# Graph attention layer: SyncE fetches one tile in a hundred row by row, GpSimd gathers the other ninety-nine

## The chip, the core and the metric

The kernel runs on one core of one Trainium2 chip. The time is the device time of one execution in microseconds. The core has TensorE (matmuls), VectorE, ScalarE, GpSimd (called POOL in the profile) and SyncE (SP), each with its own instruction stream, and sixteen DMA engines that move data between HBM and the on-chip memory (SBUF, 128 partitions). The engines wait for each other by semaphores. A DMA that is issued by SyncE or ScalarE has its descriptors made by hardware; GpSimd's indirect gathers have theirs made by GpSimd itself.

## What is computed

A graph attention layer on 12500 nodes and 400000 edges that are sorted by their target node. The node features are layer-normalized, cut off below at 0 and multiplied by a matrix of the node's type. The rest goes edge by edge:

```python
x_i = xl[dst]
x_j = xl[src]
alpha = _lrelu(jnp.concatenate([x_i, x_j, ete, eae], axis=-1) @ att_w)
amax = jax.ops.segment_max(alpha, dst, num_segments=N)
alpha = jnp.exp(alpha - amax[dst])
denom = jax.ops.segment_sum(alpha, dst, num_segments=N)
alpha = alpha / (denom[dst] + 1e-16)
msg = jnp.concatenate([x_j, eae], axis=-1) @ lin_w * alpha
out = jax.ops.segment_sum(msg, dst, num_segments=N)
```

What matters here is `x_j = xl[src]`: for each edge a row of a node table is needed, in an order that is known only at run time.

## The kernel before

**The table.** A prologue computes a table of 12544 rows with 34 numbers each (the projected features and two scores) and writes it to HBM as `table_dram`. The edges are laid out as 128 partitions of 3125 consecutive edges. A tile is one edge per partition (128 edges), a chunk is 25 tiles. There are 125 chunks, 25 turns of a loop over five chunks (`U = 5`, the slot of a chunk within a turn is `u`); each of the five slots has its own buffers `gath[u]`, `meta_sb[u]`, `attr_sb[u]` and so on.

**Three ways to one row.** Of the 25 tiles of a chunk the last five are looked up by TensorE: VectorE makes one-hot matrices (`sel_a`, `sel_b`, L1174), TensorE multiplies them with the table in SBUF (L888, L890), and VectorE reduces the result into `gath` (L1198, the function `take`). The other 20 tiles are gathered by GpSimd from `table_dram`, one indirect DMA per tile with the node numbers in `meta_sb` (`gather_chunk`, L623). The gathers of a chunk are issued in five groups of four; each group waits for a point that VectorE reaches two chunks earlier.

**VectorE** waits for `gathered[u]` and for the takes, adds the gathered rows to the edge part of the messages (L1280), forms the scores, a running maximum and two running sums by scans (L1254), and signals `sums_ready`. At the end of a chunk it makes the one-hot matrix of the target nodes two chunks ahead (L1219) from `hib_sb`, digits of the node numbers.

**SyncE** loads the inputs of the loop. In each chunk it waits for `sums_ready` of that chunk and then issues nine transfers (L522 to L530): five for the digits `hib_sb` of the chunk three ahead (L436), and one each for `meta_sb`, the selection codes (L440, L442) and `attr_sb` of the chunk five ahead (L446). It does so in 24 turns of a loop, for the chunks 0 to 119, and then issues two more digit loads. Everything on SyncE is in program order.

**ScalarE** takes exponentials, copies the sums into `rows` and stores them. After the last chunk a closing part joins the partial sums of the partitions and gathers the last rows of each node.

Of the kernel before, what the change touches and what calls it, by code (L numbers as in the profile page):

```python
# [5 lines left out]
N_NODES = 12500  # L6
# [8 lines left out]
P = 128  # L15
# [3 lines left out]
T = 25  # L19
CHUNKS = EPP // T  # L20
U = 5
ITERS = CHUNKS // U
# [15 lines left out]
TS_OF = (5, 5, 5, 5, 5)  # L38
TS = max(TS_OF)
TS_A = 3  # L40
TS_LAST = 5
SEL = CHUNKS * TS
SELECTED = ITERS * sum(TS_OF) - TS_OF[-1] + TS_LAST


def turns(n):
    return tuple(n * k // 5 for k in range(6))

# [23 lines left out]
MB = N7 * N_NODE_TYPES  # L72


def gnn_kernel(nc, x, meta, dst_rows, dst_tmajor, type_tmajor, sel_src, row_edges, row_last, edge_attr_t, node_type,
               hetero_wT, hetero_bT, edge_type_emb, edge_attr_w, att_w, lin_w, out):
    fp32, bf16, i32 = mybir.dt.float32, mybir.dt.bfloat16, mybir.dt.int32
    fp32r, fp16 = mybir.dt.float32r, mybir.dt.float16
    ALU, ACT, AX = mybir.AluOpType, mybir.ActivationFunctionType, mybir.AxisListType
    ds = bass.ds  # L80


    table_dram = nc.dram_tensor("table_dram", (N_PAD, YW), fp32, kind="Internal").ap()
# [12 lines left out]
    with ctx:  # L96
        def sb(name, shape, dt=fp32):
            return ctx.enter_context(nc.sbuf_tensor(name, shape, dt))
# [4 lines left out]
        def sb_at(name, shape, dt, place):  # L103

            return nc.alloc_sbuf_tensor_at(name, shape, dt, offset=place)

        def sem(name):
            return ctx.enter_context(nc.semaphore(name))
# [62 lines left out]
        hi_f = sb("hi_f", [P, EPP])  # L171
# [10 lines left out]
        gath = []  # L182
# [33 lines left out]
        slot_at = BPC * (P + NPP) // 2 + 1  # L216
# [5 lines left out]
        slot_place = hm_place + 4 * NG * (TS - TS_A) * ROW  # L222
        slot_a = sb_at("slot_a", [P, TS_A, ROW], fp32r, -(-slot_place // 32) * 32)
        slot_b = sb_at("slot_b", [P, TS - TS_A, ROW], fp32r, -(-(slot_place + 4 * TS_A * ROW) // 32) * 32 + 32)
        slot_pen = sb("slot_pen", [P, VW, GN], fp32r)

        table_group = [table[:, g * GN:(g + 1) * GN, 0:VW].rearrange("p n f -> p f n") for g in range(NG)]
# [130 lines left out]
        attr_in = [sem(f"attr_in{u}") for u in range(U)]  # L358
        hib_in = [sem(f"hib_in{u}") for u in range(U)]
        gathered = [sem(f"gathered{u}") for u in range(U)]  # L360
        stored = [sem(f"stored{u}") for u in range(U)]
        attr_mm = sem("attr_mm")
        eae_scaled = sem("eae_scaled")
# [50 lines left out]
        def count(n):  # L414

            return n + 1
# [5 lines left out]
        def start_at_one(eng, *sems):  # L422
            for s in sems:
                eng.sem_inc(s, 1)
# [6 lines left out]

        @block.sync
        def _(sp):
            def load_hib(c, u):
                for k, (n, at) in enumerate(zip(DIGITS, DIGIT_AT)):
                    sp.dma_start(hib_sb[HIB_OF[u]][at:at + n, :], digit_dram[k, ds(c, 1), :].rearrange("a e -> (a e)")  # L436
                                 .partition_broadcast(n)).then_inc(hib_in[u], 16)
# [7 lines left out]
            def load_attr(c, u):  # L445
                sp.dma_start(attr_sb[u][:], edge_attr_t[:, ds(c, 1), :].rearrange("k a m -> k (a m)")).then_inc(  # L446
                    attr_in[u], 16)


            first = slice(*LN_PIECES[0])  # L450
# [20 lines left out]
            for g in range(G):  # L471
                k = slice(g * F_EDGE, (g + 1) * F_EDGE)
# [46 lines left out]
            for u in range(1, U):  # L519
                load_code(u, u)  # L520
            sp.dma_start(dst_row[:], dst_rows).then_inc(rows_in, 16)
            with sp.Fori(0, ITERS - 1) as i:  # L522
                for u in range(U):
                    c = i * U + u
                    sp.wait_ge(sums_ready, count(c + 1))
                    load_hib(c + HIB_AHEAD, (u + HIB_AHEAD) % U)
                    sp.dma_start(meta_sb[u][:], meta[:, ds(c + U, 1), :].rearrange("p a m -> p (a m)")).then_inc(
                        meta_in[u], 16)
                    load_code(c + U, u)
                    load_attr(c + U, u)  # L530
            for c in range(CHUNKS - U, CHUNKS - HIB_AHEAD):
                sp.wait_ge(sums_ready, count(c + 1))
                load_hib(c + HIB_AHEAD, (c + HIB_AHEAD) % U)
# [23 lines left out]
        def _(pool):  # L557
# [23 lines left out]
            group, node, row, scaled = sel_tmp  # L581
# [46 lines left out]
                gather_chunk(0, u, u < AHEAD, T - TS_OF[u])  # L628
            with pool.Fori(1, ITERS - 1) as i:
                for u in range(U):  # L630
                    gather_chunk(i, u, False, T - TS_OF[u])
            for u in range(U):
                gather_chunk(ITERS - 1, u, False, T - (TS_OF[u] if u < U - 1 else TS_LAST))

            flag = is_unsorted(pool)
            for u in range(U):
# [371 lines left out]
        def _(dve):  # L1008
# [250 lines left out]
            def chunk(i, u, at, final):  # L1259
                c = i * U + u  # L1260
                front = c + 1
                after = (i if u < U - 1 else i + 1, (u + 1) % U)
                later = (i if u < U - 2 else i + 1, (u + 2) % U)
                last_front = isinstance(i, int) and c + 2 >= CHUNKS
                takes = TS_LAST if isinstance(i, int) and c + 2 == CHUNKS else TS_OF[after[1]]

                if final:
                    dve.wait_ge(falls_mm, 1)
                    done(v.tensor_scalar(unsorted[:], ps_misc[:, 0, 0:1], 1.0, None, ALU.min))
                    v.tensor_copy(unsorted_i[:], unsorted[:]).then_inc(unsorted_ready, 1)  # L1270
                sum_signs(c)
                if final:
                    dve.wait_ge(gathered[u], 16 * ((T - TS_OF[u]) * ITERS + TS_OF[u] - TS_LAST))
                    dve.wait_ge(sel_read, count(SELECTED))
                else:
                    dve.wait_ge(gathered[u], (i + 1) * (16 * (T - TS_OF[u])))
                    dve.wait_ge(sel_read, count(selected(i, u) + TS_OF[u]))
                dve.wait_ge(msg_mm, count(c + 1))
                for part_of_it, tiles in msg_parts:
                    last = v.tensor_tensor(part_of_it, gath[u][:, tiles, 0:VW], part_of_it, ALU.add)  # L1280
                last.then_inc(msg_added, 1)
                step(v.tensor_copy(mrun[:, 0:1], mrun[:, T:T + 1]))
                if not final:
                    if takes > TS_A:
                        select_rest(*after)
                    take(*after, 0)

                dve.wait_ge(msg_added, count(c + 1))
                dve.wait_ge(picked, count((c + 1) * PICKS))
                for part_of_it, tiles in msg_parts:  # L1290
                    last = v.tensor_tensor(alpha[:, tiles], part_of_it[:, :, F_IN], dscore[:, tiles], ALU.add)
                k = step(last)
                need(k, at)
                k = step(v.scalar_tensor_tensor(alpha[:], alpha[:], SLOPE, alpha[:], ALU.mult, ALU.max))
                need(k, at)
                k = step(v.tensor_tensor_scan(mrun[:, 1:T + 1], pen[:], alpha[:], mrun[:, 0:1], ALU.add, ALU.max))
                if not final:
                    place(0, *after, at)
                need(k, at)
                k = step(v.tensor_tensor(args[:, 1, :], mrun[:, 0:T], pen[:], ALU.add))  # L1300
                v.tensor_tensor(args[:, 0, :], alpha[:], mrun[:, 1:T + 1], ALU.subtract)
                need(k, at)
                v.tensor_tensor(args[:, 1, :], args[:, 1, :], mrun[:, 1:T + 1], ALU.subtract).then_inc(  # L1303
                    args_ready, 1)
                if not final:
                    for n in range(1, 4):
                        place(n, *after, at)
                    picks(front, 0)
                    picks(front, 1)

                dve.wait_ge(sums_ready, count(c))
                k_half = step(scan_half(0, c, u, at))
                if not final:
                    take(*after, 1)
                need(k_half, at)
                scan_half(1, c, u, at).then_inc(sums_ready, 1)
                if not final:
                    picks(front, 2)
                    attr_act(front)
                    if takes > 2:  # L1320
                        take(*after, 2)
                    picks(front, 3)
                    if not last_front:
                        select_first(*later)
                    if takes > 5:
                        take(*after, 3)
                    picks(front, 4)
                    if takes > 3:
                        take(*after, takes - 2)
                    picks(front, 5)  # L1330
                    picks(front, 6)
                    if not last_front:
                        dst_onehot(*later)
                    penalties(after[1], at)
                    if takes > 3:
                        take(*after, takes - 1)
# [330 lines left out]
```

## Time and profile before

| | |
|---|---|
| median of three runs | 3364.27 us (3363.03 to 3402.62) |
| profiled execution | 3359.11 us, its span 3356.9 us |
| busy | TensorE 90%, VectorE 88%, GpSimd 74%, ScalarE 27% of the span |
| GpSimd's gathers (L623) | 2500, 2366.8 us |
| DMA | 287.58 MB, mean 86 GB/s |
| mean granted clock of TensorE | 0.968 of full speed |

The span is the time from the first to the last instruction of the profiled execution. Engine shares are averages over the span. A row of the page with an `x` count groups like instructions; "issue" as the reason of an idle time means that the engine waited for nothing that the profile shows.

### The profile page before, as it was taken

The page shows a single profiled execution, that of the slowest core. Times are in us where ns is not written, and L with a number is a line of the kernel's source. Part 1 is how long each engine was busy: PE and PEld are TensorE (multiplying, and loading weights), DVE is VectorE, ACT ScalarE, POOL GpSimd, SP SyncE. Part 2 cuts the span into 40 slices and gives each one's busy share as a digit, 9 for nine tenths or more (in the row PEclk, how much of TensorE's full clock was granted, in tenths as well). Part 3 has the DMA queues.
Part 4 walks back from the last instruction along what each step waited for, and adds up shares of the span by engine and source line. Part 5 has one row for each costly group of instructions (what it writes and reads, how often), then busy time and mean ns, then how long its engine had stood idle before and what let it go on. Part 6 is the DMA issues. An engine that isn't in the chain of part 4 may idle for free.

```text
span 3356.9 us, 66615 instructions
## 1 busy us (share of the span) xinstructions
PE 3034.6 (90%) x21526; PEld 2581.3 (77%) x21526; DVE 2951.4 (88%) x7259; ACT 896.6 (27%) x2095; POOL 2489.4 (74%) x2630
## 2 busy tenths in 40 slices
PE   7999999999999999999999999999999999999910
PEld 5788888877878888878878878878888888888710
DVE  9889999988989989989889898899889898998836
ACT  4222232322322322222223223223222232232200
POOL 4777777777777777777777777777777777777756
PEclk8999999999999999999999999999999999999965
DMA  5233333333333333333333333333333333334523
GB/s 194 70 76 93 74 94 74 90 78 74 93 75 74 93 74 78 90 74 88 80 74 90 78 74 93 75 74 94 74 76 92 74 83 85 74 89 110 123 76 81
DMA packets 186497, 287.58 MB, mean 86 GB/s; under 512 B 73986, under 2 KB 141274, under 8 KB 185500
## 3 DMA queue, kind: packets, MB, share of 16 engines
q1 hardware_dynamic: 77084, 165.53, 16.2%
q0 software_dynamic: 84768, 52.50, 13.6%
q10 hardware_dynamic: 24288, 64.79, 5.4%
q8 instruction: 224, 3.67, 0.5%
q14 instruction: 133, 1.09, 0.1%
HBM read 210.11 MB, written 72.48 MB: 84 GB/s over the span
## 4 chain that ended last, share of the span: by engine, by line
POOL 31%; PE 26%; DVE 22%; issue 18%; DMA 3%; POOLq 0%; DVEq 0%; ACT 0%; SPq 0%; ACTq 0%
POOL gath L623 28%; PE ps_misc L888 20%; DVE sel_a L1174 8%; PE ps_pick L902 3%; DVE gath L1198 2%; DVE sel_b L1174 2%; DMA gath<-table_dram,meta 2%; DVE dscore L1206 2%; PE ps_misc L890 1%; PE ps_attr L912 1%; DVE slot_a L1180 1%; POOL hib L665 1%; DVE ps_msg L1280 1%; DVE ps_misc L1245 1%; POOL node_buf L665 1%
## 5 line engine op out<-in xcount | busy, mean ns | idle before, releaser
L623 POOL DMA_INDIRECT gath<-table_dram,meta x2500 | 2366.8, 947 | 792.7 <-issue 746.1
L888 PE MATMUL ps_misc<-parts,sel_a 128*128 128x462 f32 x5250 | 1217.1, 383 | 85.9 <-DVE gath L1198 85.9
L888 PEld LDWEIGHTS ps_misc<-parts,sel_a 128*128 128x128 f32 x5250 | 973.5, 191 | 204.9 <-DVE gath L1198 103.6
L888 PE MATMUL ps_misc<-parts,sel_b 128*128 128x462 f32 x3500 | 805.2, 381 | 28.2 <-DVE gath L1198 24.8
L888 PEld LDWEIGHTS ps_misc<-parts,sel_b 128*128 128x128 f32 x3500 | 644.0, 189 | 117.4 <-DVE gath L1198 44.4
L902 PE MATMUL ps_pick<-s_dst,onehot 122*128 122x128 bf16 x9375 | 652.5, 220 | 51.7 <-issue 22.8
L902 PEld LDWEIGHTS ps_pick<-s_dst,onehot 122*128 122x128 bf16 x9375 | 539.6, 98 | 198.2 <-issue 152.2
L1198 DVE TENSOR_REDUCE gath<-ps_misc 128x33 f32<-128x462 f32 x625 | 392.0, 627 | 154.2 <-PE ps_misc L890 154.1
L1206 DVE TENSOR_REDUCE dscore<-ps_pick 128x4 f32<-128x512 f32 x875 | 521.2, 618 | 3.0 <-PE ps_pick L902 3.0
L775 ACT ACTIVATE wts<-args 128x50 f32<-128x50 f32 x125 | 30.8, 246 | 1685.7 <-DVE args L1303 1685.7
L1174 DVE TENSOR_SCALAR sel_a<-dst_f,part_group 128x384 fp32r<-128x384 f16 x875 | 465.3, 603 | 0.0
L788 ACT COPY rows<-sums 128x825 f32<-128x825 f32 x125 | 231.1, 1849 | 501.8 <-DVE sums L1254 501.8
L1174 DVE TENSOR_SCALAR sel_b<-dst_f,part_group 128x256 fp32r<-128x256 f16 x875 | 272.3, 380 | 0.0
L1254 DVE TENSOR_TENSOR_SCAN sums<-keep,ps_misc 128x416 f32<-128x416 f32 x250 | 261.8, 1047 | 9.3 <-ACT keep L782 0.3
L765 ACT ACTIVATE hi_f<-half,hic 128x128 bf16<-128x128 f32 x625 | 243.5, 390 | 77.6 <-ACT rows L788 77.6
L1219 DVE TENSOR_SCALAR onehot<-hib,row_code 122x3200 bf16<-122x3200 bf16 x125 | 232.2, 1857 | 0.0
L767 ACT ACTIVATE hi_f<-half,loc 128x98 bf16<-128x98 f32 x625 | 226.3, 362 | 0.0
L1280 DVE TENSOR_TENSOR ps_msg<-gath,ps_msg 128x495 f32<-128x495 f32 x250 | 135.8, 589 | 80.2 <-DMA gath<-table_dram,meta 73.1
L923 PE MATMUL ps_msg<-msg_w,node_buf 80*128 80x165 f32 x1250 | 202.4, 309 | 0.0
L923 PEld LDWEIGHTS ps_msg<-msg_w,node_buf 80*128 80x128 f32 x1250 | 177.7, 190 | 0.0
L1245 DVE TENSOR_TENSOR ps_misc<-ps_msg,wts 128x240 f32<-128x240 f32 x500 | 158.9, 363 | 0.2 <-ACT wts L775 0.2
L912 PE MATMUL ps_attr<-attr,attr_w 80*80 80x320 f32 x500 | 155.1, 432 | 0.0
(244 smaller groups left out, 1866.1 us busy)
## 6 DMA issues: line engine op xcount, KB each, us to landing
hib<-digit_dram SPq DMA_DIRECT2D x125, 612.5 KB
rows_dram<-rows ACTq DMA_DIRECT2D x125, 437.5 KB
gath<-table_dram,meta POOLq DMA_INDIRECT x2500
attr<-edge_attr_t_in SPq DMA_DIRECT2D x125, 200.0 KB
dst_f<-sel_code_dram SPq DMA_DIRECT2D x125, 160.0 KB
hib<-digit_dram SPq DMA_DIRECT2D x250, 50.0 KB
rows_dram<-no_rows ACTq DMA_DIRECT2D x1, 8575.0 KB, 42.9
hib<-digit_dram SPq DMA_DIRECT2D x250, 25.0 KB
```

What stands on the lines that cost most here:

```text
L623: nc.gpsimd.indirect_dma_start(gath[u][:, t, :], None, table_dram, bass.IndirectOffsetOnAxis(ap=meta_sb[u][:, t:t + 1], axis=0)).then_inc( ...
L765: nc.scalar.activation(sign_hi[:, t, :], half128[:], ACT.Sign, bias=hic[u][:, t:t + 1], scale=-1.0)
L767: last = nc.scalar.activation(sign_lo[:, t, :], half128[:, 0:NPP], ACT.Sign, bias=loc[u][:, t:t + 1], scale=-1.0)
L788: nc.scalar.copy(rows[u][:, :, 0:VW], sums[:, :, 1:T + 1].rearrange("p f t -> p t f")).then_inc(rows_sums, 1)
L888: nc.tensor.matmul(ps_sel, rows_of[:, g, at, 0:P], parts[:, k, g, :], start=(g == 0 and k == 0), stop=False)
L902: last = nc.tensor.matmul(ps_pick[:, g % 2, j * LO:(j + 1) * LO], onehot[0:KD, t, 0:P], s_dst[0:KD, k, :], start=(k == 0), stop=(k == 2))
L923: last = nc.tensor.matmul(ps_msg[:, g // 3, g % 3 * G * VW:(g % 3 + 1) * G * VW], eae_flat[:, g * P:(g + 1) * P], msg_w[:], start=True, st ...
L1174: v.tensor_scalar(rows_of[:, g, :, 0:P], code_sb[u][:, edges], part_group[:, g:g + 1], None, ALU.is_equal)
L1198: v.tensor_reduce(gath[u][:, T - 1 - j, 0:VW], ps_sel.rearrange("p (f n) -> p f n", n=GN), AX.X, ALU.max).then_inc(sel_read, 1)
L1206: v.tensor_reduce(dscore[:, tiles], ps_pick[:, g % 2, 0:n * LO].rearrange("p (t m) -> p t m", m=LO), AX.X, ALU.max).then_inc(picked, 1)
L1219: v.tensor_scalar(onehot[0:KD, :, 0:P], hib_sb[HIB_OF[u]][0:KD, :], row_code[0:KD, :], None, ALU.is_equal).then_inc(onehot_ready, 1)
L1254: return v.tensor_tensor_scan(sums[:, f0:f1, :].rearrange("p f t -> p (f t)"), keep[:, f0:f1, :].rearrange("p f t -> p (f t)"), terms[:, 0 ...
```

## The change

In every turn but the first, the 20th tile of the first chunk (`ROW_T` = 19) is no longer gathered by GpSimd. SyncE fetches it for the next turn: in the first slot of a turn it loads the tile's 128 node numbers from a new input `row_src` into one partition of SBUF. Then, in four of the five slots, after that slot's nine transfers, it reads 32 of the numbers into registers, four at a time, and issues for each a transfer of one table row from `table_dram` into one partition of `gath[0]`. VectorE waits before the addition of the first chunk for one gather less and for the four semaphores `row_landed`. GpSimd issues 99 gathers per turn where it issued 100. The numbers that are computed stay the same.

```diff
+ROW_T = T - 1 - TS_OF[0]
+ROW_STEPS = 4
+ROWS_EACH = P // ROW_STEPS
...
+        row_ids = hi_f[32:33, slot_at:slot_at + P].bitcast(i32)
...
         @block.sync
         def _(sp):
+            start_at_one(sp, *row_landed)
...
+            def fetch_rows(k):
+
+                for first in range(k * ROWS_EACH, (k + 1) * ROWS_EACH, 4):
+                    nodes = [sp.value_load(row_ids[:, r:r + 1], min_val=0, max_val=N_NODES - 1)
+                             for r in range(first, first + 4)]
+                    for r, node in enumerate(nodes, first):
+                        sp.dma_start(gath[0][r:r + 1, ROW_T, :], table_dram[ds(node, 1), :]).then_inc(
+                            row_landed[k], 16)
+
             with sp.Fori(0, ITERS - 1) as i:
                 for u in range(U):
                     c = i * U + u
                     sp.wait_ge(sums_ready, count(c + 1))
+                    if u == 0:
+                        sp.dma_start(row_ids, row_src[ds(i + 1, 1), :]).then_inc(row_src_in, 16)
                     load_hib(c + HIB_AHEAD, (u + HIB_AHEAD) % U)
...
                     load_attr(c + U, u)
+                    if u == 0:
+                        sp.wait_ge(row_src_in, (i + 1) * 16)
+                        sp.sem_inc(row_turns, 1)
+                    if u < ROW_STEPS:
+                        fetch_rows(u)
...
             with pool.Fori(1, ITERS - 1) as i:
                 for u in range(U):
-                    gather_chunk(i, u, False, T - TS_OF[u])
+                    gather_chunk(i, u, False, T - TS_OF[u] - (u == 0))
...
-                    dve.wait_ge(gathered[u], (i + 1) * (16 * (T - TS_OF[u])))
+                    dve.wait_ge(gathered[u], (i + 1) * (16 * (T - TS_OF[u] - (u == 0))) + 16 * (u == 0))
+                    if u == 0:
+                        for k in range(ROW_STEPS):
+                            dve.wait_ge(row_landed[k], count(i * (16 * ROWS_EACH)))
...
+    row_src = src.reshape(P, ITERS, U * T)[:, :, ROW_T].T
```

The order of the instructions on SyncE, in the loop, from the last transfer of the first slot to the first of the second. Before (ISA and REGISTER_ALU are register instructions):

```order
L446 REGISTER_ALU
L446 DMA attr<-edge_attr_t_in 80x640
L436 ISA
L436 DMA hib<-digit_dram 98x3200
L436 ISA
```

And with the change, where the eight rows from the first TENSOR_LOAD to the last of the ISA and the eight of the transfers after them come eight times before the second slot's digits are loaded:

```order
L456 REGISTER_ALU
L456 DMA attr<-edge_attr_t_in 80x640
L553 REGISTER_ALU
L535 TENSOR_LOAD hi_f
L535 ISA x2
L535 TENSOR_LOAD hi_f
L535 ISA x2
L535 TENSOR_LOAD hi_f
L535 ISA x2
L535 TENSOR_LOAD hi_f
L535 ISA x2
L538 ISA
```

```order
L538 DMA gath<-table_dram 1x34
L538 ISA
L538 DMA gath<-table_dram 1x34
L538 ISA
L538 DMA gath<-table_dram 1x34
L538 ISA
L538 DMA gath<-table_dram 1x34
L535 TENSOR_LOAD hi_f
```

Nothing of the old work is moved; the loads and transfers of 32 rows stand between one slot's nine transfers and the next slot's.

On VectorE, at the addition of the gathered rows in the first chunk of a turn, the wait before was:

```order
L1276 ISA
L1277 ISA [waits gathered0]
L1280 TENSOR_TENSOR ps_msg<-gath,ps_msg 128x495 [waits msg_mm,sel_read]
L1280 TENSOR_TENSOR ps_msg<-gath,ps_msg 128x330
L1282 COPY mrun<-mrun 128x1
```

And it is now:

```order
L1302 ISA
L1305 ISA [waits gathered0]
L1306 ISA [waits row_landed2,row_landed3,row_landed1,row_landed0]
L1309 TENSOR_TENSOR ps_msg<-gath,ps_msg 128x495 [waits msg_mm,sel_read]
L1309 TENSOR_TENSOR ps_msg<-gath,ps_msg 128x330
L1311 COPY mrun<-mrun 128x1
```

The addition, and all that stands behind it on VectorE, now also waits for the rows that SyncE sent.

## Rows read from the trace of the kernel before

**Rows 1.** The page, part 1: busy time and instructions of each engine.
```profile
PE 3034.6 (90%) x21526; PEld 2581.3 (77%) x21526; DVE 2951.4 (88%) x7259; ACT 896.6 (27%) x2095; POOL 2489.4 (74%) x2630
```

**Rows 2.** Waits: waiting engine and line, releaser, total us, times, longest.
```profile
POOL gath L623 <- issue: 746.1, 2448, 0.3
...
POOL gath L623 <- DVE dscore L1206: 15.5, 51, 0.3
```

**Rows 3.** Timeline of GpSimd: start us, us, instruction, idle before it.
```profile
1536.03 0.94 POOL L623 DMA_INDIRECT gath<-table_dram,meta  x1 [0.30 <-issue]
1537.28 0.94 POOL L623 DMA_INDIRECT gath<-table_dram,meta  x1 [0.31 <-issue]
```

**Rows 4.** Timeline of SyncE: first slot of its loop, and slot 120 chunks later.
```profile
127.32 2.15 SPq L436 DMA_DIRECT2D hib<-digit_dram  x5
...
3120.10 2.15 SPq L436 DMA_DIRECT2D hib<-digit_dram  x5
```

**Rows 5.** Busy time in a stretch of 125 us in the loop.
```profile
1489.00:1614.00 125.00, 118.77 (x852) 100.99 (x848) 112.78 (x285) 34.32 (x81) 94.51 (x101) 1.00 0.34 81
```

**Rows 6.** Timeline of SyncE, one slot; then line L436: min/median/max ns.
```profile
1539.70 2.12 SPq L436 DMA_DIRECT2D hib<-digit_dram  x5
1542.02 0.36 SPq L527 DMA_DIRECT2D meta<-meta_in  x1
1542.56 0.93 SPq L440 DMA_DIRECT2D dst_f<-sel_code_dram  x1
1543.58 0.37 SPq L442 DMA_DIRECT2D hi_f<-sel_slot_dram  x1
1544.12 0.33 SPq L446 DMA_DIRECT2D attr<-edge_attr_t_in  x1
...
L436 SPq DMA_DIRECT2D hib<-digit_dram x625: 252/277/587, 63.4 to 3145.7; - x157
L436 SPq FUSED_REGOPS  x600: 37/37/57, 127.2 to 3090.7; - x150
L436 SPq MOVE hib<-digit_dram x600: 29/29/38, 127.3 to 3090.8; - x150
```

**Rows 7.** Waits of SyncE's queue, the largest.
```profile
SPq L436 <- DVE sums L1254: 2469.8, 122, 46.9
```

**Rows 8.** Line L428, one load of a number into a register.
```profile
L428 SPq TENSOR_LOAD <-unsorted_i x1: 472/472/472, 3204.4 to 3204.4; - x1
L428 POOLq TENSOR_LOAD <-unsorted_i x1: 516/516/516, 3204.5 to 3204.5; - x1
L428 SPq FUSED_REGOPS  x1: 179/179/179, 3205.0 to 3205.0; - x1
...
L428 SPq SEQ_ASSERT  x1: 18/18/18, 3205.2 to 3205.2; - x1
...
L428 PEldq TENSOR_LOAD <-unsorted_i x1: 492/492/492, 3212.4 to 3212.4; - x1
...
L428 ACTq TENSOR_LOAD <-unsorted_i x1: 485/485/485, 3213.4 to 3213.4; - x1
...
L428 DVEq TENSOR_LOAD <-unsorted_i x1: 552/552/552, 3215.8 to 3215.8; - x1
```

**Rows 9.** Line L539, the next instruction of SyncE.
```profile
L539 SPq EVENT_SEMAPHORE  x2: 28/28/28, 3205.3 to 3215.5; - x2
```

**Rows 10.** Timeline of SyncE in the prologue.
```profile
8.35 7.17 SPq L468 DMA_DIRECT2D meta<-meta_in  x5
15.57 0.43 SPq L473 DMA_DIRECT2D attr_w<-edge_attr_w_in  x1
16.04 0.42 SPq L474 DMA_DIRECT2D msg_w<-lin_w_in  x1
```

**Rows 11.** DMA issues by line: count, KB each, us from issue to landing.
```profile
msg_w<-att_w_in SPq DMA_DIRECT2D x5, 0.1 KB, 4.3
...
scores_w<-att_w_in SPq DMA_DIRECT2D x2, 0.1 KB, 1.7
```

**Rows 12.** Timeline of VectorE: the addition of a chunk and its second scan.
```profile
1528.45 1.09 DVE L1280 TENSOR_TENSOR ps_msg<-gath,ps_msg 128x495 f32<-128x495 f32 x2 [0.60 <-DMA gath<-table_dram,meta]
...
1538.46 1.07 DVE L1254 TENSOR_TENSOR_SCAN sums<-keep,ps_misc 128x442 f32<-128x442 f32 x1
```

**Rows 13.** Timeline of TensorE near the start; then the stretch with its clock.
```profile
82.19 1.46 PE L902 MATMUL ps_pick<-s_dst,onehot 122*128 122x128 bf16 x12 [16.82 <-DVE s_dst L1442]
83.41 5.37 PE L888 MATMUL ps_misc<-parts,sel_a 128*128 128x462 f32 x14
...
90.55 3.18 PE L888 MATMUL ps_misc<-parts,sel_a 128*128 128x462 f32 x14
...
82.00:88.00 6.00, 5.81 (x24) 5.23 (x25) 0.69 (x1) 0.00 (x0) 4.48 (x6) 0.50 0.90 332
```

**Rows 14.** Timeline of TensorE in the loop.
```profile
1537.75 3.24 PE L888 MATMUL ps_misc<-parts,sel_a 128*128 128x462 f32 x14 [0.28 <-DVE gath L1198]
```

More of the change, by code:

```diff
@@ L72, with gnn_kernel @@
 MB = N7 * N_NODE_TYPES
-def gnn_kernel(nc, x, meta, dst_rows, dst_tmajor, type_tmajor, sel_src, row_edges, row_last, edge_attr_t, node_type,
+def gnn_kernel(nc, x, meta, dst_rows, dst_tmajor, type_tmajor, sel_src, row_edges, row_last, row_src, edge_attr_t, node_type,
                hetero_wT, hetero_bT, edge_type_emb, edge_attr_w, att_w, lin_w, out):
@@ L360, in gnn_kernel @@
         gathered = [sem(f"gathered{u}") for u in range(U)]
+        row_src_in = sem("row_src_in")
+        row_turns = sem("row_turns")
+        row_landed = [sem(f"row_landed{k}") for k in range(ROW_STEPS)]
         stored = [sem(f"stored{u}") for u in range(U)]
@@ L630, in _ @@
                 for u in range(U):
-                    gather_chunk(i, u, False, T - TS_OF[u])
+                    gather_chunk(i, u, False, T - TS_OF[u] - (u == 0))
             for u in range(U):
-                gather_chunk(ITERS - 1, u, False, T - (TS_OF[u] if u < U - 1 else TS_LAST))
+                gather_chunk(ITERS - 1, u, False, T - (TS_OF[u] if u < U - 1 else TS_LAST) - (u == 0))
             flag = is_unsorted(pool)
@@ L1647 @@
         "row_last_in": rows[:, -1],
+        "row_src_in": row_src,
         "edge_attr_t_in": attr.reshape(G * F_EDGE, CHUNKS, TG * P),
```

## The prediction

> **What bounds the kernel now.** I read the page first. GpSimd, TensorE and VectorE are all busy for 74 to 90% of the span [rows 1], so the shares do not say which one sets the pace. The list of waits does [rows 2]: GpSimd's gathers idled 746.1 us in 2448 pieces of at most 0.3 us with nothing to wait for, and only 15.5 us for VectorE. That idle time is the gap between one gather and the next, not slack. GpSimd's timeline shows it: gathers start every 1.25 us, 0.94 us of work and 0.30 us of gap, without a break [rows 3]. Twenty gathers per chunk are 25.0 us. SyncE's first slot of the loop starts at 127.32 and the one 120 chunks (24 turns of five) later at 3120.10 [rows 4], so a turn takes 2992.8 / 24 = 124.7 us, a chunk 24.9: exactly GpSimd's twenty gathers. GpSimd sets the pace, and VectorE (112.8 us busy in a stretch of 125) and TensorE (118.8) stand 5 to 10% behind it [rows 5]. SyncE has work of 4.9 us per chunk (2.12 for the five hib transfers, the last one of the slot ends at 1544.45 against a first start at 1539.70, and 0.15 of register work before it) and idles some 20 us [rows 6]. Its wait for sums adds up to 2469.8 us in 122 waits [rows 7].
>
> **What is taken away.** In each of 24 turns GpSimd issues 99 gathers in place of 100 (the pitch in [rows 3]): 24 x 1.25 = 30 us at the very most, 0.9%. No form of this change can reach 2% faster.
>
> **What is added on SyncE.** 24 x 128 = 3072 times: a load of a node number into a register, its range check, and a transfer of one row of 34 numbers. The listing shows that each load is followed at once by its two register instructions, which need the loaded value, before the next load comes. The trace has one such load on SyncE, near the end [rows 8]: TENSOR_LOAD 472 ns, FUSED_REGOPS 179, SEQ_ASSERT 18, with starts at 3204.4, 3205.0 and 3205.2, and SyncE's next instruction at 3205.3 [rows 9]. The work is 0.67 us and there are three gaps of about 40 ns (the five hib transfers show gaps of that size: 2.12 us less 5 x 0.277, 4 x 0.037 and 4 x 0.029 is 0.47 over the 12 gaps between them and the eight register instructions among them [rows 6]). So a load costs 0.80 us. That fits the starts. It was the first instruction after a semaphore wait, on a quiet chip. On the other four engines the same load took 485 to 552 ns [rows 8], so 472 is not a chance value.
>
> The row transfer has its own address arithmetic, as each hib transfer has, and takes the place of one of them in the sequence: 2.12 / 5 = 0.43 us each [rows 6]. The trace has no transfer of one row with a computed address. Bounds: small transfers with fixed addresses at the start took 0.42 us and came every 0.46 to 0.47 us [rows 10], with 0.14 us of register work on top 0.60. I take 0.43, since the 4-row hib pieces in the same loop are nearest in kind, and keep 0.60 for the range.
>
> A row therefore costs SyncE 0.80 + 0.43 = 1.23 us, and 32 of them 39.4 us. They are put into a slot with about 20 us free. **SyncE becomes the bound.**
>
> **The sum.** What closes the circle: SyncE's slot for the first chunk of a turn starts when that chunk's sums are ready. It then has four slots with rows: 4 x 4.9 of the old work, 0.43 for the transfer of the node numbers, and 128 x 1.23 = 157.4 of rows. VectorE may not add the gathered rows of the next turn's first chunk before the last row has landed. I take 2.0 us for that; small transfers of 0.1 KB landed in 1.7 us on an idle queue and in 4.3 behind others [rows 11]. From that addition (start 1528.45) to the end of the second scan (1538.46 + 1.07 = 1539.53) VectorE needs 11.1 us [rows 12], and SyncE's slot starts 0.2 us later. The fifth slot, 4.9 us, has no rows and lies beside this. The slots between wait for nothing, since their chunks' sums are ready long before; the hib transfer three chunks ahead stands at the front of its slot and delays no one beyond this circle. One turn: 19.6 + 0.4 + 157.4 + 2.0 + 11.1 + 0.2 = **190.7 us**, against 124.7. Over 24 turns that is 4577 in place of 2993 us, and the prologue, the last turn and the end stay: 3356.9 - 2993 + 4577 = 4941 us span. The profiled run's own time is 2.2 us above its span, and it lies 5 us (0.15%) under the median 3364.27, so I say **4943 us**. GpSimd's 30 us vanish in this, because GpSimd then waits.
>
> The general rule: per turn 33.3 + 128 x price. SyncE is hidden only if a row costs under (124.7 - 33.3) / 128 = 0.71 us. 2% of the time, which is about what a measurement here tells from no change, is 67 us or 2.8 us per turn, so slower by 2% begins at 0.74 us.
>
> **Where it could go otherwise.**
>
> *The loads of a group overlap.* The code reads four numbers and then issues four transfers. If the wait for the value is paid once per group and everything else vanishes with it, a load costs 0.80 / 4 = 0.20 and a row 0.63: below 0.71, so hidden. Then GpSimd stays the bound with one gather less: 3359 - 30 = about 3330 us, no slower. If only the 472 are shared and the register work shrinks to its size at L436 (37 + 18 + a 29 for issuing, and three gaps: 0.2 each), the group takes 0.47 + 0.8, a row 0.32 + 0.43 = 0.75, a turn 129.3 us, the whole 3470. Against it: the range check needs the value and stands between the loads, and its 179 ns where such an instruction takes 37 elsewhere [rows 6, 8] look like part of the wait. The Trainium skill, page "DMA: Bandwidth & Descriptors", section "Latency and other measured facts", gives a floor of about 600 ns for such a load and says that the compiler unrolls four times to amortize it. By that rule with the four in one, an estimate is 0.15 + 0.43 = 0.58 per row and no slowdown; without the amortizing it would be 0.60 + 0.43 = 1.03. The one load in the trace is slower than that, and no run shows four in a row. I give the hidden case 0.06 and the cases between (rows at 0.74 to 1.05 us, 3450 to 4400 us) 0.12.
>
> *The transfers issue more slowly.* At 0.60 us a row costs 1.40, a turn 212.5 us, the whole 5466. At the start, behind the large loads of the inputs, five meta transfers took 7.17 us to issue [rows 10]; at such 1.43 each, a turn would take 319 us and the whole 8000. For it: 128 transfers are sent after the large hib ones. Against it: a row is 136 bytes and in the loop only single issues reach 0.93 us [rows 6]. Chance 0.12, nearly all of it near the first figure.
>
> *TensorE falls to its lower clock.* It would idle some 70 us of each turn. 118.8 us of its work [rows 5] at half the clock are 238, a turn over 240 and the whole above 6100. Against it: near the start it idled 16.8 us, and the 6 us that follow have a granted clock of 0.50, the lower level of 1.2 GHz; the first fourteen selecting matmuls there took 5.37 us, but the next fourteen 3.18 [rows 13], about what they take in the loop [rows 14]. So it pays 2 us after a pause and recovers. In the 11.1 us of the circle that is 1 to 3 us per turn, 24 to 72 in all. Chance 0.03 for the full loss.
>
> *The change does not do what it says*, for instance the rows are fetched but someone waits elsewhere: the listing shows the added instructions and the wait for row_landed plainly. 0.02, counted with no change.
>
> **The numbers.** Forecast (row 1.05 to 1.35 us, 4400 to 5400 us): 0.65. More than 2% slower 0.92, within 2% 0.07, faster 0.01. Outside the forecast the turns are 24 x (33.3 + 128 x price) on 366 us that stay. The range reaches from a row at 0.95 us (a turn of 155: 4100 us) to one at 1.44 (218: 5600), which takes in the slower transfers with the clock's 24 to 72 us: 4100 to 5600 us holds the forecast, most of the slower transfers and a third of the in-between cases, some 0.8 in all.
>
> **What would show it.** In the profile after: SyncE's sequencer without pauses in four of five slots; about 39 us between the last attr transfer of a slot and the next hib transfer; a pitch of two loads near 0.8 us and of two row transfers near 0.43; VectorE's addition (L1280 of before) at the first chunk of a turn waiting tens of us for gath rows sent by SyncE; the one-hot of hib (L1219) late in most chunks, because its transfer now comes every 44 us; GpSimd's gathers with long waits for VectorE; 190 us from one turn to the next. What would make it wrong: load pitches of 0.2 to 0.3 us inside a group, or row transfers over 0.6 us.

## The result, and the profile after

| | before | with the change |
|---|---|---|
| median | 3365.2 us | 4436.87 us |
| profiled span | 3356.9 us | 4434.1 us |
| ratio | | 1.315, 95% interval 1.306 to 1.324 |

The change makes the kernel slower by 31%. Forecast were 4943 us with a range of 4100 to 5600, so the direction and the place are right and the size is too large by 506 us: 1072 us were lost where 1578 were forecast. Executions of the kernel before come in two bands, most near 3365 us and some near 3400 us; ratios and intervals average over both, so they can differ from the ratio of the medians by up to 0.4%.

The page of the changed kernel, parts 1 and 4 (busy time, then the chain of work that ended last):

```profile
PE 3151.8 (71%) x21526; PEld 2690.4 (61%) x21526; DVE 2955.9 (67%) x7259; ACT 897.5 (20%) x2095; POOL 2477.6 (56%) x2606
...
SPq 65%; issue 21%; PE 6%; DVE 5%; POOL 2%; DMA 1%; DVEq 0%; ACT 0%; POOLq 0%; ACTq 0%
SPq L535 35%; SPq L538 21%; PE ps_misc L914 4%; SPq L446 4%; SPq L456 1%; SPq L452 1%; SPq L450 1%; DVE sel_b L1200 1%; SPq L548 1%; POOL hib L691 1%; DVE sums L1280 1%; DMA gath<-table_dram 1%; PE ps_misc L889 1%; DVE gath L1224 0%; DVE sel_a L1200 0%
```

VectorE's busy time is what it was (2951.4 in [rows 1]); every engine's share has fallen. The chain runs through SyncE's queue for 65% of the span: L535 is the load of a node number, L538 the transfer of a row. Its new waits (waiting line, releaser, total us, times, longest):

```profile
POOL gath L649 <- DVE ps_msg L1309: 953.8, 58, 44.0
...
DVE ps_msg L1309 <- DMA gath<-table_dram: 647.3, 24, 27.9
...
DVE onehot L1245 <- DMA hib<-digit_dram: 467.7, 48, 24.0
```

GpSimd, which in [rows 2] waited 15.5 us for VectorE, now waits 954 us at its gathers for VectorE's additions and 194 us more at the point of that row. VectorE waits in two places: 24 times, once per turn, for the rows that SyncE sent, and twice per turn for the digits of the one-hot matrix. SyncE's queue itself waits little now (2469.8 us in [rows 7]):

```profile
SPq L546 <- DVE sums L1280: 150.8, 24, 46.1
```

One turn on SyncE's timeline (start, us, instruction; the numbers are its first slot, the end of its fourth, and the beginning of the next turn):

```profile
2160.61 2.13 SPq L446 DMA_DIRECT2D hib<-digit_dram  x5
...
2164.96 0.44 SPq L456 DMA_DIRECT2D attr<-edge_attr_t_in  x1
2168.15 31.55 SPq L538 DMA_DIRECT2D gath<-table_dram  x32
2199.90 2.11 SPq L446 DMA_DIRECT2D hib<-digit_dram  x5
...
2284.80 30.93 SPq L538 DMA_DIRECT2D gath<-table_dram  x32
2315.90 2.48 SPq L446 DMA_DIRECT2D hib<-digit_dram  x5
...
2320.12 0.33 SPq L456 DMA_DIRECT2D attr<-edge_attr_t_in  x1
2329.50 0.24 SPq L546 DMA_DIRECT2D hi_f<-row_src_in  x1
2329.95 2.13 SPq L446 DMA_DIRECT2D hib<-digit_dram  x5
```

Slots follow each other every 39.3 us (2160.61 to 2199.90), with 34.5 us between the last old transfer of a slot and the next slot. From 2160.61 to 2329.95 a turn takes 169.3 us; over all 24 it is 169.5, against 124.7 in [rows 4], and 24 x 44.8 = 1076 us are the whole difference. The circle closes as forecast: the last row is sent at 2315.7, and VectorE's timeline shows what follows:

```profile
2316.93 1.09 DVE L1309 TENSOR_TENSOR ps_msg<-gath,ps_msg 128x495 f32<-128x495 f32 x2 [25.82 <-DMA gath<-table_dram]
...
2328.23 1.08 DVE L1280 TENSOR_TENSOR_SCAN sums<-keep,ps_misc 128x442 f32<-128x442 f32 x1
```

It had waited 25.8 us for the rows, and its sums are ready at 2329.31, 0.2 us before SyncE's next turn begins. The lines of the loads (count, ns min/median/max):

```profile
L535 SPq TENSOR_LOAD <-hi_f x3072: 260/268/1182, 133.2 to 4181.3; - x192
L535 SPq FUSED_REGOPS  x3072: 147/147/178, 133.7 to 4181.6; - x192
L535 SPq SEQ_ASSERT  x3072: 18/18/33, 133.9 to 4181.8; - x192
...
L538 SPq DMA_DIRECT2D gath<-table_dram x3072: 224/225/838, 135.8 to 4183.3; - x192
```

The load of [rows 8] took 472 ns; here the median is 268. Sorted by place in a group of four, the medians are 518, 262, 274 and 266 ns. That is what the first experiments ask about.

### The profile page after: what moved, and what is told of

Read it like the earlier page. It is cut to its first block, busy times and chain, and to the rows that moved or that the text cites. A ratio compares the mean times of both kernels' runs of the same rounds, so it can differ in the third digit from the quotient of the medians.

```text
span 4434.1 us, 85245 instructions
## 1 busy us (share of the span) xinstructions
PE 3151.8 (71%) x21526; PEld 2690.4 (61%) x21526; DVE 2955.9 (67%) x7259; ACT 897.5 (20%) x2095; POOL 2477.6 (56%) x2606
## 4 chain that ended last, share of the span: by engine, by line
SPq 65%; issue 21%; PE 6%; DVE 5%; POOL 2%; DMA 1%; DVEq 0%; ACT 0%; POOLq 0%; ACTq 0%
SPq L535 35%; SPq L538 21%; PE ps_misc L914 4%; SPq L446 4%; SPq L456 1%; SPq L452 1%; SPq L450 1%; DVE sel_b L1200 1%; SPq L548 1%; POOL hib L691 1%; DVE sums L1280 1%; DMA gath<-table_dram 1%; PE ps_misc L889 1%; DVE gath L1224 0%; DVE sel_a L1200 0%
## 5 line engine op out<-in xcount | busy, mean ns | idle before, releaser
L914 PE MATMUL ps_misc<-parts,sel_a 128*128 128x462 f32 x5250 | 1318.1, 406 | 643.0 <-DVE gath L1224 642.9
L914 PEld LDWEIGHTS ps_misc<-parts,sel_a 128*128 128x128 f32 x5250 | 1060.9, 208 | 764.6 <-DVE gath L1224 648.0
L928 PE MATMUL ps_pick<-s_dst,onehot 122*128 122x128 bf16 x9375 | 679.0, 225 | 453.4 <-DVE onehot L1245 424.6
L928 PEld LDWEIGHTS ps_pick<-s_dst,onehot 122*128 122x128 bf16 x9375 | 561.1, 100 | 604.9 <-issue 531.1
```

Of the source, the lines that this page charges most:

```text
L914: nc.tensor.matmul(ps_sel, rows_of[:, g, at, 0:P], parts[:, k, g, :], start=(g == 0 and k == 0), stop=False)
L928: last = nc.tensor.matmul(ps_pick[:, g % 2, j * LO:(j + 1) * LO], onehot[0:KD, t, 0:P], s_dst[0:KD, k, :], start=(k == 0), stop=(k == 2))
```

## The experiments

All were compared with the kernel before on the same chip (medians 3360 to 3367 us there). Times are medians. A turn's length is (end of the sums of chunk 120 less that of chunk 0) / 24, as above.

### Where does the load's price come from?

Groups of one:

```diff
-                for first in range(k * ROWS_EACH, (k + 1) * ROWS_EACH, 4):
+                for first in range(k * ROWS_EACH, (k + 1) * ROWS_EACH, 1):
                     nodes = [sp.value_load(row_ids[:, r:r + 1], min_val=0, max_val=N_NODES - 1)
-                             for r in range(first, first + 4)]
+                             for r in range(first, first + 1)]
```

> The changed kernel with one load and one row transfer in turn (groups of 1 in place of 4). In the changed kernel the first load of each group took 0.52 us and the other three 0.27. Theory A: a load right behind a transfer is slow. Then every load takes 0.52 us, load and check 0.81, a row 1.23 in place of 1.04, a turn 36.4 + 157 = 194 us, the kernel 5020 us. Theory B: every fourth number is slow because of its place in memory (it begins 16 new bytes). Then three of four loads stay at 0.27 and the time stays at 4437 us.

5039 us, a turn of 194.6 us. Every load is now slow, in all places:

```profile
L535 SPq TENSOR_LOAD <-hi_f x3072: 437/491/1777, 134.4 to 4785.6; - x192
```

The same with `8` for both `4`:

> The changed kernel with eight loads and then eight row transfers. Theory A (slow behind a transfer): one load of eight is slow, a row costs 0.58 + 0.42 = 1.00 us, the kernel 98 us less than 4437, 4340 us. Theory B (slow by its place): the first and the fifth load of a group are slow and the time stays at 4437 us.

4279 us, a turn of 162.9 us. The fifth load of eight has a median of 267 ns, the first 518. Theory B falls in both runs: a load is slow when it stands right behind a row transfer, not by the place of its number. A rival is left, that a load is slow because time has passed since the load before it. The traces answer it: in the changed kernel 48 loads come 0.60 to 0.64 us after the end of another load, with a pause of SyncE and no transfer between them, and take 262 to 274 ns; in the run without the check at the end of this section only 0.46 us pass, but a transfer lies between, and the load takes 496 ns. The turn is 6.6 us shorter where theory A gave 4.1. The mean load fell from 340 to 304 ns, which is 4.7 us for 128; the other 1.9 us were not followed.

Loads without transfers:

```diff
-                    for r, node in enumerate(nodes, first):
-                        sp.dma_start(gath[0][r:r + 1, ROW_T, :], table_dram[ds(node, 1), :]).then_inc(
-                            row_landed[k], 16)
...
-                    gather_chunk(i, u, False, T - TS_OF[u] - (u == 0))
+                    gather_chunk(i, u, False, T - TS_OF[u])
```

> The loads and their range checks are kept, the row transfers are left out, and GpSimd gathers all 100 tiles again. If SyncE's time per slot is the whole cause, 32 loads of 0.53 us (theory A: none is behind a transfer) are 17 us, of 0.60 (theory B) 19 us; both fit beside the 4.9 us of old work in a chunk of 24.9, so 3364 us, no slowdown, as no one waits for the loads. The load's length by its place in the group tells A from B. Rival: the loads disturb other engines (the selecting matmuls and VectorE read the same memory), then it is slower than 3364 although SyncE has room.

3360 us against 3361, ratio 0.997 (0.994 to 1.000): no change. The median load is short, the first of a group as well (266 ns), apart from the one behind the slot's old transfers:

```profile
L535 SPq TENSOR_LOAD <-hi_f x3072: 260/267/670, 162.3 to 3116.1; - x192
```

So 3072 loads with their checks are free while they fit, and no disturbance of the other engines shows in the time.

Transfers without loads:

```diff
-                    nodes = [sp.value_load(row_ids[:, r:r + 1], min_val=0, max_val=N_NODES - 1)
-                             for r in range(first, first + 4)]
+                    nodes = [i * U + r for r in range(first, first + 4)]
```

> The loads are left out; the 128 row transfers per turn are kept, with an address computed from the turn's number, so they bring other rows than the right ones; GpSimd gathers 99 tiles of 100 as in the changed kernel. A row costs 0.42 us, 13.5 per slot, which fits. If GpSimd is the bound, 24 gathers of 1.25 us are saved: 3335 us (0.9% faster than before). Rival: VectorE and TensorE, 5 to 10% behind GpSimd, take over part of it, 3345 to 3364 us. If the transfers are what delays, it is above 3430.

3331.6 us, ratio 0.990 (0.987 to 0.994): faster by the 29 us that 24 gathers at GpSimd's pitch are worth. A turn is 123.5 us, 1.2 less than before. This holds three things at once: 3072 row transfers are free while they fit, GpSimd is the bound of the kernel before, and the most that the change could ever have given is 0.9%. The rows fetched here lie side by side in the table; the right rows, which lie apart, were not fetched in a run without loads. Neither half of what was added costs anything alone; SyncE's sum does.

One load and one transfer in turn, without the range check:

```diff
-                    nodes = [sp.value_load(row_ids[:, r:r + 1], min_val=0, max_val=N_NODES - 1)
-                             for r in range(first, first + 4)]
+                    nodes = nc.values_load_multi_w_load_instructions(
+                        row_ids[:, first:first + 1], engines=[mybir.EngineType.SP], min_val=0, max_val=N_NODES - 1,
+                        skip_runtime_bounds_check_because="the input holds node numbers below N_NODES")[1]
```

> Groups of one as in the run with groups of 1 (5039 us, turn 194.6), but without the range check, that is without FUSED_REGOPS and SEQ_ASSERT. If their 0.29 us (0.152 + 0.018 and the gaps) are paid in full: a row 1.23 - 0.27 = 0.96 us, a turn 160 us, 4205 us. If the 152 ns are a wait for the loaded value, the transfer's own address arithmetic takes them over: a row 1.08, a turn 175, 4570 us.

4180 us, a turn of 159.0. Against the run with groups of one a turn is shorter by 35.6 us, 0.278 per row. The check is paid in full, and its 147 to 152 ns are not a wait for the loaded value: the register instruction of the transfer, which now is the first to need the value, takes 37 ns (line L539), no more than with the check. The load stays at 0.50 us:

```profile
L535 SPq TENSOR_LOAD <-hi_f x3072: 437/496/1155, 135.2 to 3931.0; - x192
```

### What closes the circle?

```diff
+        spare = sb("spare", [P, YW])
...
-                        sp.dma_start(gath[0][r:r + 1, ROW_T, :], table_dram[ds(node, 1), :]).then_inc(
+                        sp.dma_start(spare[r:r + 1, :], table_dram[ds(node, 1), :]).then_inc(
...
-                        for k in range(ROW_STEPS):
-                            dve.wait_ge(row_landed[k], count(i * (16 * ROWS_EACH)))
```

> The changed kernel, but the fetched rows go into a spare buffer that nobody reads, VectorE does not wait for them, and GpSimd gathers all 100 tiles. SyncE's work is the same. If the circle is as forecast (last row lands, VectorE adds, sums, next slot), SyncE no longer idles in the fifth slot: a turn is its work alone, 39.2 + 39.2 + 39.3 + 37.9 + 4.7 = 160.3 us in place of 169.5, the kernel 4437 - 221 = 4216 us. Rival: the late hib transfers alone hold up VectorE and the wait for rows is covered by them, then it stays near 4437 us.

4293 us, a turn of 163.3. The wait for the landed rows counts, but for 6.2 us per turn, not 9.2; the forecast of 4216 was 77 us too low. The fifth slot was to take 4.7 us and takes 9.3 to the next turn's first slot. The reason shows on SyncE's own instructions at the loop's end. In the changed kernel (starts in us, of one turn), the jump back to the head of the loop and the next instruction:

```profile
L541 SPq COMPARE_BRANCH  x1: 53/53/53, 2320.6 to 2320.6; - x1
L541 SPq FUSED_REGOPS  x1: 56/56/56, 2324.2 to 2324.2; - x1
```

and in the kernel before:

```profile
L522 SPq COMPARE_BRANCH  x1: 45/45/45, 1594.5 to 1594.5; - x1
L522 SPq FUSED_REGOPS  x1: 50/50/50, 1594.8 to 1594.8; - x1
```

The jump takes 3.6 us here where it took 0.3 (medians over the turns 3.8 and 0.2; 3.7 in this experiment). In the changed kernel it lies beside the wait for the sums and costs nothing; in this experiment nothing covers it. The Trainium skill, page "Runtime: NRT & Kernel Launch", section "Instruction fetch mechanics", says that a taken branch whose target is outside the two pages of 256 instructions held by the engine has to fetch the target page first. The rows agree that a long loop pays and a short one does not: one turn of SyncE's loop had 133 recorded instructions and has 906 with the change. They do not show the limit of 512: VectorE's loop of 434 recorded instructions took 2.7 us for its jump in the kernel before. The fetching itself can be seen in part 3 of the profile (queue, packets, MB, share), first before, then with the change:

```profile
q14 instruction: 133, 1.09, 0.1%
...
q14 instruction: 347, 2.83, 0.2%
```

There are 214 packets of 8 KB more, 8.9 per turn. In SyncE's straight code the changed kernel shows a pause of about 0.35 us at every 128th recorded instruction, seven per turn, where gaps are else 0.04 us.

### Is it the price times the number of rows, and what is the room?

80 rows and 96 rows per turn, into the spare buffer, with VectorE's wait kept:

```diff
-ROWS_EACH = P // ROW_STEPS
+ROWS_EACH = 20
```

(24 for the second run.)

> The changed kernel with 80 rows per turn in place of 128 (20 in each of four slots), into a spare buffer whose landing VectorE still waits for; GpSimd gathers all 100 tiles. From the changed kernel a row costs 1.07 us with all that goes with it (34.2 us for 32) and a turn 32.7 us besides. Theory turn: what counts is the whole turn, 32.7 + 80 x 1.07 = 118.3 us, under the 124.7 of before, so 3361 us, no change. Theory slot: what counts is each slot, 4.7 + 20 x 1.07 = 26.1 us against 24.9, so a turn takes at least 5 x 26.1 = 130.5 us and the kernel 3500 us.

> The same with 96 rows per turn (24 per slot). Theory turn: 32.7 + 96 x 1.07 = 135.4 us, 3361 + 24 x 10.7 = 3618 us. Theory slot: 5 x (4.7 + 25.7) = 152 us, 4016 us. If the cost were not in proportion to the rows (for instance a fixed wait in each slot), it would be far from 3618.

96 rows: 3627 us, a turn of 135.7 where 135.4 was expected. The cost is in proportion to the rows. 80 rows: 3405 us, ratio 1.012 (1.006 to 1.017), a turn of 126.5. Theory slot (3500) falls, but theory turn was not exact: 1.8 us per turn are lost although SyncE has room. At the first VectorE instruction of a turn stands a wait that the profile gives no releaser for:

```profile
DVE sign_sums L1240 <- issue: 88.2, 23, 5.0
```

It is 57.7 in the changed kernel, and 56.9 in the kernel before. It is VectorE's own jump back; the median gap behind its branch is 4.4 us here and 2.7 to 2.9 in the others. The rise from 56.9 to 88.2 us is 1.4 us per turn, most of the 1.8; the rest was not followed. With 80 rows SyncE's fifth slot starts some 8 us after the sums, and in most turns it jumps back within 1.1 us of VectorE. Two turns of this run, VectorE's branch and its next instruction; SyncE branched at 1629.6 in the first and at 1756.5 in the second:

```profile
L1521 DVEq COMPARE_BRANCH  x1: 63/63/63, 1632.8 to 1632.8; - x1
L1521 DVEq FUSED_REGOPS  x1: 63/63/63, 1635.6 to 1635.6; - x1
```

```profile
L1521 DVEq COMPARE_BRANCH  x1: 56/56/56, 1755.4 to 1755.4; - x1
L1521 DVEq FUSED_REGOPS  x1: 63/63/63, 1759.8 to 1759.8; - x1
```

With SyncE's branch 3 us earlier VectorE's jump takes 2.8 us, with the two 1.1 us apart 4.4. Over the 23 turns of this one run, the 18 with at most 1.1 us between the branches have jumps of 3.3 to 5.3 us, the five with 2.6 to 4.9 us between them have 2.7 to 3.0. So the rows were spread over all five slots, 16 in each, to move SyncE's jump:

```diff
-ROW_STEPS = 4
-ROWS_EACH = 20
+ROW_STEPS = 5
+ROWS_EACH = 16
...
-                        for k in range(ROW_STEPS):
+                        for k in range(ROW_STEPS - 1):
                             dve.wait_ge(row_landed[k], count(i * (16 * ROWS_EACH)))
```

> The same 80 rows per turn, but 16 in each of all five slots, so that SyncE jumps back to the head of its loop about 22 us after the sums of the fifth chunk and not 12 us; VectorE does not wait for the fifth slot's rows. With 20 rows in four slots the kernel took 3405 us, a turn 126.5 us, and VectorE's own jump back, which began 3 us after SyncE's, took 4.4 us where it takes 2.7 to 2.8 elsewhere. Theory collision: the two jumps fall together and VectorE's code comes later; apart, its jump takes 2.7 us again and a turn 124.7 us: 3361 us. Theory volume: the number of SyncE's instructions and transfers costs 1.8 us per turn wherever they stand: 3405 us.

3367.2 us against 3367.1, ratio 0.998 (0.994 to 1.001); a turn of 124.95. The wait is back at its old size:

```profile
DVE sign_sums L1241 <- issue: 57.9, 23, 2.7
```

The loss goes away with the same number of instructions and transfers, so volume is not its cause. The edit moves SyncE's jump and also ends the lag of its slots. The five turns with 2.6 us or more between the branches speak for the first: their fourth slots start 7 to 8 us after the sums as in the other turns, and their jumps are short. That the two engines' code fetches get in each other's way is the likely reason and was not tested.

### Can the idea be made to fit?

One load instruction that fills several registers, without the check, as in the diff above with `first:first + 4` and a step of 4, then 16 and 32:

> One load instruction fills four registers, no range check, then four row transfers. Theory C (the registers share one trip): 0.52 to 0.6 us per group, 0.14 + 0.42 = 0.56 us per row, below the 0.71 that SyncE has room for; hidden, GpSimd's saving shows: 3332 us as with transfers only. Theory D (each register pays its own trip): 0.52 + 3 x 0.27 = 1.3 us per group, 0.33 + 0.42 = 0.75 per row, a turn 132 us, 3545 us.

> One load instruction fills sixteen registers, no range check, then sixteen row transfers. Theory C: 0.04 + 0.42 = 0.46 us per row, hidden, 3332 us. Theory D: 0.52 + 15 x 0.27 = 4.6 us per group, 0.29 + 0.42 = 0.71 per row, a turn at the edge of the room, 3340 to 3420 us.

> All 32 node numbers of a slot by one load instruction, no range check, then 32 row transfers; GpSimd gathers 99 of 100. The loads of 4 and 16 took 1.13 and 3.50 us, so 0.34 + 0.2 per number: 6.7 us for 32, a row 0.21 + 0.42 = 0.63, a turn 32.7 + 81 = 114 us for SyncE, hidden. With GpSimd's gather saved 3332 us if nothing else moves; the run with loads of 16 (0.64 per row) gave 3375, so if that was the pace of the slots (25.0 us each) and not chance, this one gives 3360 to 3375 as well.

The three loads (ns min/median/max), of 4, 16 and 32 registers:

```profile
L535 SPq TENSOR_LOAD <-hi_f x768: 1036/1126/3396, 134.1 to 3143.1; - x192
```

```profile
L535 SPq TENSOR_LOAD <-hi_f x192: 3439/3522/3557, 172.0 to 3124.5; - x192
```

```profile
L535 SPq TENSOR_LOAD <-hi_f x96: 6644/6677/6730, 132.5 to 3056.8; - x96
```

(3522 - 1126) / 12 = 200 and (6677 - 3522) / 16 = 197 ns per register. Theory C, one shared trip, falls; theory D had the right kind and too high a price (0.27). None of the times was met exactly: the loads of 4 took 3406 us where 3332 or 3545 were expected, those of 16 3375 us (theory D: 3340 to 3420), those of 32 3354 us, between 3332 and the 3360 to 3375 of the other guess. The Trainium skill, page "Runtime: NRT & Kernel Launch", section "Instruction fetch mechanics", states about 200 ns per register even in bulk, for loads by the runtime; these runs agree.

| | median | ratio, 95% | turn |
|---|---|---|---|
| loads of 4 | 3406.0 | 1.012 (1.007 to 1.017) | 126.5 us |
| loads of 16 | 3375.0 | 1.000 (0.996 to 1.004) | 124.7 |
| loads of 32 | 3354.2 | 0.997 (0.994 to 1.000) | 123.8 |
| transfers only | 3331.6 | 0.990 (0.987 to 0.994) | 123.5 |

From 31% slower the idea comes to even. The version with loads of 32 cannot be told from the kernel before. Its turn is near that of the transfers alone in the profiled execution (3343 us), but other executions took up to 3373 us, and why they spread was not followed. The gathers saved are worth 29 us in all these runs, so against transfers only the loads of 32 still lose 23 us and those of 16 lose 43. One trace of it: TensorE's unexplained wait at its own jump (`PE ps_pick <- issue`, 23 times) is 41.1 and 48.5 us in them, against 22.8 before and 22.1 with transfers only.

## Why the prediction was right, and what was mis-sized

**The bound before** was right: GpSimd's gathers, with 1.25 us for each. The run with transfers only gives their price back (29 us for 30).

**That SyncE becomes the bound, and the circle**, were right. By the forecast's own steps, one turn in us:

| step | forecast | measured |
|---|---|---|
| rows, four slots | 157.4 | 136.9 |
| old work of four slots | 19.6 | 18.8 |
| last transfer to VectorE's addition | 2.0 | 1.0 |
| addition to sums | 11.1 | 12.3 |
| sums to next turn's hib, with the node numbers | 0.6 | 0.6 |
| turn | 190.7 | 169.5 |

The measured column holds medians over the turns, from one slot's first hib transfer to the next; the 1.0 counts from the fifth slot's first hib transfer, right behind the last row, whose own issue ends 1.2 us before the addition. 20.5 of the 21.2 us lie in the first row of the table. The other errors nearly cancel (0.8 and 1.0 us too much, 1.2 too little), which is luck, and so is that 4437 us still lies in the forecast's inner band of 4400 to 5400, by 37 us.

**The step that was mis-sized is "A load costs 0.80 us".** The one load in the trace of before, 0.47 us with 0.18 for the check, was taken for the price of every load. The first of each four does cost 0.81 us (0.52 + 0.15 + 0.02 and gaps), the other three 0.55, so the mean is 0.61. With 0.42 for a transfer a row is 1.03 us in the timeline. It is 1.07 with what is outside the medians: SyncE's pauses of 0.35 us, about every 23 us in its long code, and single loads and row transfers that took up to 1.2 and 0.8 us. The run with groups of one is what was forecast: a row every 1.23 us (1.27 with those extras), and 5039 us measured where the forecast's sum for 1.23 is 4943. The trace of before had a sign of it. SyncE's recorded instruction before the load of [rows 8] (3204.4) is a transfer:

```profile
3202.89 0.35 SPq L536 DMA_DIRECT2D x_end<-x_in  x1
```

So its 472 ns fit the loads behind a transfer. But a semaphore wait lay between them, and in each run with single loads the 24 that stand behind a transfer and then a semaphore instruction took some 450 ns; what a load behind a wait alone takes, no run tells.

**The transfer's price**, 0.43 us from the hib transfers [rows 6], was right: 0.42. The upper bound of 0.60, from transfers in the prologue [rows 10], was not reached, and the rival built on it did not happen.

**One sign was wrong.** The one-hot matrix was to be late in most chunks; it waited for its digits 48 times in 125, twice per turn.

**The rival of overlapping loads** was right about the sign of the error and wrong about its cause. The loads do not overlap; they are cheaper when no transfer stands before them. The argument against it, that the check's 179 ns were part of the wait for the value, is refuted: they are 147 to 152 ns for every load and go away in full with the check. The rule of the Trainium skill, page "DMA: Bandwidth & Descriptors", section "Latency and other measured facts", with a floor of 600 ns and unrolling by four to amortize it, is too high here as a floor: 260 ns at the least. What four in a group save here is the extra of the first, 0.25 us.

**The clock.** TensorE idled 25.5 us before the circle's last part, and paid as in [rows 13]:

```profile
2320.91 5.66 PE L914 MATMUL ps_misc<-parts,sel_a 128*128 128x462 f32 x14 [25.51 <-DVE gath L1224]
...
2327.96 3.19 PE L914 MATMUL ps_misc<-parts,sel_a 128*128 128x462 f32 x14
```

```profile
2300.00:2316.00 16.00, 0.00 (x0) 0.00 (x0) 0.00 (x0) 0.00 (x0) 0.00 (x0) 0.50 0.00 0
2317.00:2322.00 5.00, 1.09 (x3) 0.98 (x4) 4.93 (x21) 0.00 (x0) 2.56 (x3) 0.50 0.65 195
```

The stretches show TensorE with nothing to do at a granted clock of 0.50 (the lower level, 1.2 GHz), and still at 0.50 when it starts again; its first fourteen matmuls take 5.66 us and the next fourteen 3.19. VectorE waits 1.27 us for them in the middle of its sums. This is the 1.2 us by which "addition to sums" was too short, within the 1 to 3 us that the rival allowed. In the run with the rows elsewhere, where VectorE does not wait for the rows, the same stretch has a median of 11.0 us.

**The room.** The forecast said that a row has to cost less than 0.71 us. The loads of 4 (1.13 / 4 + 0.42 = 0.70 and the gaps and pauses, 0.73 measured) are just above and lose 1.2%; those of 16 (0.65) are below and cannot be told from the kernel before, though the 29 us of saved gathers do not show in them either; the rule does not account for that.

## What to carry to other kernels

An engine that only issues transfers and idles four fifths of the time has less room than it seems: what counts is the sum of its work over the circle of waits that it stands in, here 91 us per turn, and past that point every microsecond shows. Take the price of a small instruction from several of its kind in the order in which they will stand, and where the trace has only one, forecast with its bounds on both sides. Before moving work off the bound, multiply what one unit is worth there (1.25 us) and what it costs elsewhere (128 times 1 us): here even the ideal version was worth 0.9%.

## What was not expected of the hardware

- A register load right behind a transfer on the same queue took 0.47 to 0.52 us, and 0.26 to 0.27 us behind another load.
- A load instruction that fills 4, 16 or 32 registers took 1.13, 3.52 and 6.68 us: 0.2 us for each register more.
- With 906 instructions in SyncE's loop in place of 133, its jump back took 3.1 to 4.3 us in place of 0.2 to 0.3, and pauses of about 0.35 us came at every 128th recorded instruction of its straight code.
- VectorE's jump back took 3.3 to 5.3 us where SyncE's fell within 1.1 us of it in the run with 80 rows; it took 2.7 to 3.0 in the same run elsewhere and in the kernel before.
